# An eight-sequence attention and FFN layer on one core: the opening recast in split form, and b2 moved from the down projection to VectorE

## The edit

- The inputs of the first projection are loaded in halves on two issuing engines, and its matmuls go by halves; six warming matmuls instead of eight.
- Sequence 1 is projected in split form from `u1_f`, with `split_u(1)` on ScalarE and GpSimd.
- The opening's lists of ScalarE, VectorE and GpSimd are put in another order; on GpSimd the rests of w2 (1 to 3), of wo and of the tables now stand between the wait for `z` of sequence 1 and `add_bo(1)`.
- The selector matmul and what prepared it are gone. b2 is loaded to all 128 partitions, and VectorE adds gate times b2 to `x1` in two operations for each sequence, between `make_gate` and `residual2`.

```diff
@@ sync
-            sp.dma_start(u_f[:, :, :], uT[0]).then_inc(ld_u, 16)
-            sp.dma_start(wqkv_f[:, 0, :], wqkvT[:, 0, :]).then_inc(ld_wqkv[0], 16)
+            for k in range(KD):
+                sp.dma_start(u_f[:, k, :], uT[0][:, k, :]).then_inc(ld_u0[k], 16)
...
+            sp.dma_start(b2_rows[:, :], b2.partition_broadcast(P)).then_inc(ld_b2, 16)
@@ tensor
+            def project32_k():
+                for k in range(KD):
+                    pe.wait_ge(ld_u0[k], 16)
+                    pe.wait_ge(ld_wk[k], 16)
+                    for e in range(KD):
+                        last = pe.matmul(projected(0, 0, e), wqkv_f[:, 0, k * D + e * P:k * D + (e + 1) * P],
+                                         u_f[:, k, :], start=k == 0, stop=k == KD - 1)
...
             def ffn_down_hi(s, t, mid, pairs=range(NG)):
-                pe.wait_ge(w2_hi_done, NG)
-                pe.wait_ge(w2_lo_done, NG)
-                pe.wait_ge(b2_set, 1)
-                pe.wait_ge(sel_set, 1)
...
+                        if s == t == 0:
+                            pe.wait_ge(w2_hi_done, f // 2 + 1)
+                            pe.wait_ge(w2_lo_done, f // 2 + 1)
...
-                pe.matmul(FFN[t][:, 0, :], sel[:, :], b2_hi[:, :], start=False, stop=True).then_inc(ffn_ready, 1)
...
-            keep_warm(bank[2], 8)
+            keep_warm(bank[2], 6)
+            project32_k()
+            project32(1)
             filters(0)
             transpose_kv(0)
             filters(1)
             forward32(0)
-            for e in range(KD):
-                project32(0, 2, e)
-            for m in range(2):
-                for e in range(KD):
-                    project32(1, m, e)
+            project32(2)
+            project(1, which=(0, 1))
+            project(1, which=(2,), parts=(0,))
             inverse(0)
-            project32(1, 2, 0)
-            project32(1, 2, 1)
+            project(1, which=(2,), parts=(1,))
             attention_out32(0)
@@ vector
+            def raise_x1(s):
+                dve.wait_ge(gate_ready, s + 2)
+                dve.wait_ge(x1T_ready, s + 1)
+                dve.wait_ge(score_ready, 2 * (s + 1) + 2)
...
+                for t in range(NT):
+                    dve.scalar_tensor_tensor(out=x1[s % 2][:, t, :], in0=b2_rows[:, :], scalar=gate[:, t:t + 1],
+                                             in1=x1[s % 2][:, t, :], op0=ALU.mult, op1=ALU.add).then_inc(x1_raised, 1)
...
                 make_gate(i)
+                raise_x1(i)
...
+            residual1(0)
             shifted(1, 1)
-            residual1(0)
-            set_b2()
             filter_products(1, 0)
+            split_x1T(0)
             filter_products(1, 1)
-            split_x1T(0)
@@ gpsimd
             rest_wqkv(0)
+            split_u(1)
             rest_wqkv(1)
             rest_wqkv(2)
-            rest(tab_hi_done, tab_lo[:, :], tables[:, 0:2 * P], tab_hi[:, :], tab_lo_done)
-            pool.wait_ge(ld_bo, 16)
-            add_bo(0)
             add_products(0, 0)
             add_products(0, 1)
             pool.wait_ge(z_ready, 2)
+            pool.wait_ge(ld_bo, 16)
+            add_bo(0)
             rest_w1(0)
             rest_w1(1)
             split_u(2)
             rest_w1(2)
+            deviation(0, 0, x1_ready, 0)
             rest_w1(3)
-            rest(wo_hi_done, wo_lo[:, :], wo_f[:, :], wo_hi[:, :], wo_lo_done)
             rest_w2(0)
-            rest_w2(1)
-            deviation(0, 0, x1_ready, 0)
-            rest_w2(2)
             add_products(1, 0)
             add_products(1, 1)
             pool.wait_ge(z_ready, 4)
+            rest_w2(1)
+            rest_w2(2)
             rest_w2(3)
+            rest(wo_hi_done, wo_lo[:, :], wo_f[:, :], wo_hi[:, :], wo_lo_done)
+            rest(tab_hi_done, tab_lo[:, :], tables[:, 0:2 * P], tab_hi[:, :], tab_lo_done)
             add_bo(1)
             schedule(pool, body, start=1)
```

More of the change, by code:

```diff
@@ L75, in program @@
         bo = sb("bo", [P, D])
[L76 to L79, removed]
+        b2_rows = sb("b2_rows", [P, D])
         warm = sb("warm", [P, P])
-        sel = sb("sel", [P, P], f32r)
         ssm = sb("ssm", [P, NT, D])
@@ L138, in program @@
         ld_tab, ld_cols, ld_b2, ld_rw = sem("ld_tab"), sem("ld_cols"), sem("ld_b2"), sem("ld_rw")
-        ld_wqkv = [sem(f"ld_wqkv{n}") for n in range(3)]
+        ld_wqkv = [None] + [sem(f"ld_wqkv{n}") for n in (1, 2)]
         ld_bo, ld_wo, ld_w1, ld_w2, ld_ssm = sem("ld_bo"), sem("ld_wo"), sem("ld_w1"), sem("ld_w2"), sem("ld_ssm")
         ld_u, ld_x, stored = sem("ld_u"), sem("ld_x"), sem("stored")
-        zeroed, ones_set = sem("zeroed"), sem("ones_set")
+        zeroed = sem("zeroed")
         tab_hi_done, tab_lo_done = sem("tab_hi_done"), sem("tab_lo_done")
@@ L148, in program @@
         w2_hi_done, w2_lo_done = sem("w2_hi_done"), sem("w2_lo_done")
-        b2_hi_done, b2_lo_done, b2_set = sem("b2_hi_done"), sem("b2_lo_done"), sem("b2_set")
-        sel_set, warm_set = sem("sel_set"), sem("warm_set")
+        warm_set = sem("warm_set")
+        x1_raised = sem("x1_raised")
         cols_set = sem("cols_set")
@@ L153, in program @@
         ld_u1 = sem("ld_u1")
+        ld_u0 = [sem(f"ld_u0_{n}") for n in range(KD)]
+        ld_wk = [sem(f"ld_wk{n}") for n in range(KD)]
         edge_step, edges_set = sem("edge_step"), sem("edges_set")
@@ L183, in program @@
         shift_done = [sem("shift1_done"), sem("shift2_done")]
-        started = [(u_hi_done, FILL), (u_lo_done, FILL), (kvT_lo_done, FILL),
+        started = [(u_hi_done, 1), (u_lo_done, 1), (kvT_lo_done, FILL),
                    (y2_hi_done, 1), (y2_lo_done, 1), (r2_ready, 2), (score_ready, 2), (h_lo_done, NG), (ffn_ready, 2), (gate_ready, 1), (tanh_done, 1),
@@ L236, in _ @@
         def _(sp):
-            sp.dma_start(u_f[:, :, :], uT[0]).then_inc(ld_u, 16)
-            sp.dma_start(wqkv_f[:, 0, :], wqkvT[:, 0, :]).then_inc(ld_wqkv[0], 16)
+            for k in range(KD):
+                sp.dma_start(u_f[:, k, :], uT[0][:, k, :]).then_inc(ld_u0[k], 16)
             sp.dma_start(cols[:, :], cols_in).then_inc(ld_cols, 16)
-            sp.dma_start(wqkv_f[:, 1, :], wqkvT[:, 1, :]).then_inc(ld_wqkv[1], 16)
+            sp.dma_start(skip[:, :], drow).then_inc(ld_ssm, 16)
             sp.dma_start(tables[:, :], tables_in).then_inc(ld_tab, 16)
-            sp.dma_start(skip[:, :], drow).then_inc(ld_ssm, 16)
-            sp.dma_start(ssm[:, :, :], ssmT).then_inc(ld_ssm, 16)
+            sp.dma_start(u1_f, uT[1]).then_inc(ld_u1, 16)
             sp.dma_start(wqkv_f[:, 2, :], wqkvT[:, 2, :]).then_inc(ld_wqkv[2], 16)
-            sp.dma_start(u1_f, uT[1]).then_inc(ld_u1, 16)
             for done, one in started:
@@ L249, in load_u @@
             def load_u(s):
-                sp.wait_ge(u_hi_done, s)
-                sp.wait_ge(u_lo_done, s)
-                if s == FILL:
+                if s == 2:
                     sp.wait_ge(qkv_ready, 3)
+                else:
+                    sp.wait_ge(u_hi_done, s)
+                    sp.wait_ge(u_lo_done, s)
                 sp.dma_start(u_f[:, :, :], uT[s]).then_inc(ld_u, 16)
@@ L275, in _ @@
             sp.dma_start(wo_f[:, :], woT).then_inc(ld_wo, 16)
-            sp.wait_ge(zeroed, 1)
-            sp.dma_start(b2_f[0:1, :], b2).then_inc(ld_b2, 16)
-            sp.dma_start(b2_f[32:33, :], b2).then_inc(ld_b2, 16)
             sp.dma_start(w2_f[:, :], w2).then_inc(ld_w2, 16)
@@ L313, in tab, with project32, project @@
                 return tab_hi[:, n * P:(n + 1) * P], tab_lo[:, n * P:(n + 1) * P]
[L315 to L324, removed]
-                for k in range(KD):
[L326 to L333, removed]
+            def project32_k():
+                for k in range(KD):
+                    pe.wait_ge(ld_u0[k], 16)
[3 more added lines that the diff above has]
+                                         u_f[:, k, :], start=k == 0, stop=k == KD - 1)
+                        if k == KD - 1:
+                            last.then_inc((half_ready, qkv_ready)[e], 1)
+            def project32(m):
+                pe.wait_ge(ld_wqkv[m], 16)
+                for e in range(KD):
+                    for k in range(KD):
+                        last = pe.matmul(projected(0, m, e), wqkv_f[:, m, k * D + e * P:k * D + (e + 1) * P],
+                                         u_f[:, k, :], start=k == 0, stop=k == KD - 1)
+                    if e == 0 and m < 2:
+                        last.then_inc(half_ready, 1)
+                last.then_inc(qkv_ready, 1)
+            def project(s, which=range(3), parts=range(KD)):
                 for m in which:
                     pe.wait_ge(u_hi_done, s + 1)
-                    if s == FILL:
+                    if s == 1:
                         pe.wait_ge(wqkv_hi_done, m + 1)
@@ L346, in project @@
                             pe.wait_ge(gelu_done, NG * (s - FILL))
-                    for e in range(KD):
+                    for e in parts:
```

(65 more changed lines are left out.)

## The program it belongs to

```python
q, k, v = (u @ W.T + b for W, b in ((Wq, bq), (Wk, bk), (Wv, bv)))   # 256x256 weights
q, k = conv3(q), conv3(k)                    # depthwise, three causal taps
kv = k * v
y = irfft(rfft(kv, 2L) * rfft(ssm, 2L))[:L] + kv * D_skip
x1 = layernorm(u + (y * q) @ Wo.T + bo)
gate = sigmoid(x1 @ router_weight + router_bias)
h = gelu(x1 @ w1 + b1)                       # 256 -> 1024
out = layernorm(x1 + gate * (h @ w2 + b2))   # 1024 -> 256
```

## Baseline

| | |
|---|---|
| median of 3 runs | 197.07 us (196.98 to 198.67) |
| the profiled execution's own time | 196.69 us |
| its span | 194.7 us, granted TensorE clock 0.997 |
| TensorE busy | 184.9 us, 95% of the span |
| VectorE busy | 156.7 us, 80% |
| GpSimd busy | 109.2 us, 56% |
| ScalarE busy | 102.8 us, 53% |
| chain that ended last | PE 79%, DVE 9%, issue 5%, ACT 3%, POOL 2% |
| longest wait of TensorE | 2.0 us, for `x1` of sequence 0, before the transposes at 31.32 us |

### One profiled run, no edit

How to read it: one execution, slowest core, us unless ns; L and a number is a source line. 1 busy time by engine, 2 the same in 40 slices (tenths; PEclk the granted TensorE clock), 3 DMA queues, 4 the chain that set the end, 5 groups by cost and what they waited for, 6 DMA issues and landing times.

```text
span 194.7 us, 4149 instructions
## 1 busy us (share of the span) xinstructions
PE 184.9 (95%) x1452; PEld 179.5 (92%) x1452; DVE 156.7 (80%) x392; ACT 102.8 (53%) x239; POOL 109.2 (56%) x119
## 2 busy tenths in 40 slices
PE   7999995999999999999999999999999989999990
PEld 7787995999999999999999999999999989998990
DVE  2669799949998689959997799959996899547853
ACT  3668725682527913694537823693547725741800
POOL 1495999793746736663836645663836345941111
PEclk9999999999999999999999999999999999999998
DMA  6993020000300050000500050000200030010101
GB/s 183 349 408 101 3 108 2 3 2 3 108 0 0 2 151 16 3 0 6 156 3 0 7 161 0 0 3 10 97 3 2 3 108 0 0 57 2 54 3 54
DMA packets 7130, 10.57 MB, mean 54 GB/s; under 512 B 707, under 2 KB 5062, under 8 KB 6854
## 3 DMA queue, kind: packets, MB, share of 16 engines
q1 hardware_dynamic: 7110, 10.31, 16.1%
HBM read 8.21 MB, written 2.10 MB: 53 GB/s over the span
## 4 chain that ended last, share of the span: by engine, by line
PE 79%; DVE 9%; issue 5%; ACT 3%; POOL 2%; POOLq 0%; DVEq 0%; ACTq 0%
PE bank L300 13%; PE bank L439 8%; PE bank L443 8%; PE bank L440 8%; PE bank L380 7%; PE bank L304 7%; PE bank L488 6%; PE bank L489 6%; PE bank L497 6%; PE bank L326 3%; PE bank L431 2%; PE bank L310 2%; DVE acc L749 2%; PE bank L398 1%; POOL rstd L1022 1%
## 5 line engine op out<-in xcount | busy, mean ns | idle before, releaser
L632 ACT ACTIVATE h_f<-bank,cols 128x256 f32<-128x256 f32 x64 | 30.8, 487 | 33.5 <-PE bank L443 33.4
L1015 POOL TENSOR_TENSOR h_lo<-h_f,h_hi 128x512 fp32r<-128x512 f32 x28 | 37.0, 1328 | 11.3 <-ACT h_hi L634 10.5
L1022 POOL TENSOR_TENSOR rstd<-var_eps,mhalf 128x2 f32<-128x2 f32 x15 | 11.0, 734 | 44.4 <-DVE var_eps L831 44.4
L439 PE MATMUL bank<-x1T_hi,w_hi 128*128 128x256 f32 x128 | 33.5, 287 | 0.5 <-ACT x1T_hi L622 0.5
L440 PE MATMUL bank<-x1T_hi,w_lo 128*128 128x256 f32 x128 | 32.8, 281 | 0.0
L488 PE MATMUL bank<-w_hi,h_hi 128*128 128x256 f32 x128 | 32.6, 292 | 0.0
L489 PE MATMUL bank<-w_lo,h_hi 128*128 128x256 f32 x128 | 31.6, 282 | 0.0
L634 ACT ACTIVATE h_hi<-bank,cols 128x256 fp32r<-128x256 f32 x56 | 27.6, 493 | 0.0
L749 DVE SCALAR_TENSOR_TENSOR acc<-bank,cols,acc 128x255 f32<-128x255 f32 (+1 forms) x64 | 26.5, 472 | 0.1
L439 PEld LDWEIGHTS bank<-x1T_hi,w_hi 128*128 128x128 f32 x128 | 24.1, 188 | 0.9 <-ACT x1T_hi L622 0.9
L488 PEld LDWEIGHTS bank<-w_hi,h_hi 128*128 128x128 f32 x128 | 24.1, 188 | 0.4 <-DVE h_hi L898 0.2
(11 more groups left out here) (113 smaller groups left out, 460.8 us busy)
## 6 DMA issues: line engine op xcount, KB each, us to landing
x_f<-u_in SPq DMA_DIRECT2D x8, 256.0 KB, 2.9
w_f<-w_in SPq DMA_DIRECT2D x2, 1024.0 KB, 7.2
u_f<-uT_in SPq DMA_DIRECT2D x7, 256.0 KB, 3.0
out<-r SPq DMA_DIRECT2D x7, 256.0 KB, 3.2
wqkv_f<-wqkvT_in SPq DMA_DIRECT2D x3, 256.0 KB, 2.9
tables<-tables_in SPq DMA_DIRECT2D x1, 320.0 KB, 4.3
ssm<-ssmT_in SPq DMA_DIRECT2D x1, 256.0 KB
h_f<-uT_in SPq DMA_DIRECT2D x1, 256.0 KB, 4.6
```

Source lines behind the costliest of these rows:

```text
L439: pe.matmul(hid(s, g)[:, j, :], w1_hi[:, fs[k]], x1T_hi[:, k, :], start=k == 0, stop=False)
L632: last = act.activation(h_f[:, g, j, :], hid(s, g)[:, j, :], ACT.Gelu_apprx_tanh, bias=bias)
L1015: pool.tensor_tensor(h_lo[:, 2 * g:2 * g + 2, :], h_f[:, g, :, :], h_hi[:, 2 * g:2 * g + 2, :], ALU.subtract).then_inc(h_lo_done, 1)
```

## A guess before measuring

TensorE was taken to bound the bodies, without gaps, and VectorE to be tightest at the transitions. Opening +1.5, transitions +5.2 and selectors elsewhere -0.6 gave about +6 us, so 203.0 us, range 198.0 to 206.0.

## On the chip

New time over old: 1.046, so slower.

The changed kernel takes 206.65 us (206.1 to 206.97, five runs) against 197.07 us: ratio 1.046, 95% interval 1.042 to 1.050. It is slower by 9.6 us, 0.65 us beyond the predicted range. The profiled execution has a span of 204.8 us (194.7 before) and a granted clock of 0.98.

The account below looks back on a forecast made before the run.

Parts of the forecast that it names:

- both places of the loss: TensorE waiting in four transitions between bodies, 5.2 us, and in the first down projection, 1.5 us beyond the opening's gain.
- z comes about 2 us sooner: In the opening, z of sequence 1 was to be ready about 2 us earlier than in the kernel before.
- ends near 46: In the opening, the last h_lo was to end near 46 us instead of 43.90, behind about 4.5 us of added GpSimd work.
- the opening is lost and some 1.5 us more: TensorE's wait in the first down projection was to use up the opening's gain and cost some 1.5 us more.
- The pair on VectorE: At the end of a body, VectorE's two new SBUF-only operations beside GpSimd's x_f addition: 1.8 us, not 0.8.
- Each of four transitions: TensorE was to wait about 1.3 us in each, 5.2 us in all, partly offset by the selectors already counted there.
- The slack: Between VectorE's end of x1T_lo and TensorE's use of it: about 0.7 us, of which the selectors' absence takes 0.24 us.
- The selector matmuls: Sixteen taken off TensorE, at 0.12 us each in bodies without gaps: 1.9 us.
- The sum: +1.5 us opening, +5.2 us transitions, -0.6 us selectors outside the four transitions: about +6 us.
- The forecast gain of about 3 us ahead of the transposes of sequence 0: In the opening, split products for sequence 1 and earlier residual and moments were to start the x1 transposes some 3 us sooner.
- The way to a faster kernel: VectorE's pair at 0.4 us per operation and an early-finished opening keeping 3 us: about 194 us; faster by over 1%: 0.15.

Follow-up runs that it names:

- the b2 part: The kernel before with only the selector matmuls replaced by VectorE's two gate-times-b2 operations, its opening unchanged: 201.09 us, ratio 1.018.

## Looking back

### Why the prediction was wrong

The direction and both places of the loss were as forecast; the size was not: 203.0 us (198.0 to 206.0) was forecast and 206.65 us measured. Nor was the order of the two causes: the transitions were put at 5.2 us and the opening at 1.5 us, and the opening lost more. The main cause of the measured outcome is GpSimd's work list in the opening: with its four added items cut to almost nothing the kernel took 201.47 us, 5.2 us less. The second is that the two new VectorE operations meet GpSimd's addition: with that addition held back the kernel took 202.80 us, 3.85 us less.

**The failed step is the opening: "z comes about 2 us sooner", the last h_lo "ends near 46", "the opening is lost and some 1.5 us more".** z came 0.7 us later, `h_lo` ended at 48.87 us, and the next sequence's transposes came 6.7 us late: the term of 1.5 us was 5.2 us too small. The list itself was sized well: about 4.5 us forecast, 4.9 us measured for the added rests, which stretched the time from z to the last `h_lo` by 4.3 us (8.59 us before, 12.85 us after). Two things were missed.

First, z of sequence 1. The first half of the q projection of sequence 1 now stands before the inverse transform and needs its bank back from VectorE's convolution taps, for which TensorE waits 1.7 us. And `split_x1T` now stands between the two filter products, so that GpSimd's sum behind them comes later (33.51 us, 32.80 before) and meets VectorE's first subtraction for z, which took 1.39 us instead of 0.80:

```profile
33.83 0.80 DVE L801 TENSOR_TENSOR z<-MA 128x512 f32<-128x512 f32 x1
```

```profile
33.95 1.39 DVE L799 TENSOR_TENSOR z<-MA 128x512 f32<-128x512 f32 x1
```

With both places taken back the filter products began 0.8 us sooner, z came 1.6 us sooner and the time fell by 1.5 us. The further 1.4 us that TensorE waited for a bank behind the moved `split_x1T` stands beside this chain: z is not made from the matmuls that waited.

Second, the waits for `h_lo` also cost clock: the granted clock was 0.57 to 0.58 from 46 to 54 us, and from the output projection of sequence 1 to the next transposes (44.42 to 51.70 us before, 49.53 to 58.36 us after) TensorE needed 8.8 us instead of 7.3. Without the backlog the clock stayed full. The Trainium skill, TensorE: Matmul & The Clock Gate, "What's actually happening", tells of two levels, 1.2 and 2.4 GHz, chosen by the engine's recent activity; the trace agrees, with matmuls 0.21 us apart at 50 us and 0.12 us apart at 55 us, behind a stretch broken by four waits.

The other steps:

- **The pair on VectorE was put at 1.8 us, because it reads SBUF only and falls beside GpSimd's x_f addition.** Right: 1.79 us, and 0.88 us with GpSimd held. By the Trainium skill, SBUF — State Buffer, "Who interferes with whom", a VectorE instruction with two SBUF inputs contends with a GpSimd instruction that reads SBUF, and one with at most one SBUF input, outside the two-port modes, does not. The trace agrees: one operation of the pair took 916 ns at the median beside GpSimd and 482 ns with it held, while in the kernel before the two residuals, with one input in PSUM, took only 0.88 us together beside the same addition.
- **Each of four transitions was to make TensorE wait 1.3 us, 5.2 us in all.** Right in number and somewhat high in size: against the kernel with the two operations left out, the four transitions cost 4.3 us, 1.1 us each. The net growth against the kernel before is 3.4 us, as each body is shorter by two selector matmuls. The slack was taken at `x1T_lo` (0.7 us; its rows give 0.79 us), but the waits that the trace shows ended with VectorE's residual.
- **The selector matmuls were counted at 0.12 us each, 1.9 us in all.** In bodies free of waits this held: with the new VectorE operations left out, a body took 21.46 us instead of 21.74.
- **The sum did not use these 1.9 us in full.** It took off only 0.6 us for the selectors outside the four transitions. Eight of the sixteen stand outside, which is 1.0 us, and the eight inside take another 1.0 us off the 5.2 us; so its own terms give +4.8 us and about 202 us. The slip moved the forecast nearer to the measured time, by luck.
- **The forecast gain of about 3 us ahead of the transposes of sequence 0** was 1.04 us. With the two places of the order taken back it was 1.87 us (they start at 29.45 instead of 31.32 us), so the 1.7 us wait explains at most 0.8 us of what was missing; the rest stays open.
- **The way to a faster kernel, the pair fitting between GpSimd's instructions and ScalarE and GpSimd finishing early,** did not happen in the kernel as changed. With GpSimd's addition held back the pair did take 0.88 us together and the transition waits went.

The prices of the two parts do not simply add up. In the old opening the b2 part cost 4.1 us after the gain of the selector matmuls; with those 1.9 us (an estimate from sixteen at 0.12 us) its two operations cost some 6.0 us there. Dropping them from the changed kernel, in which the selectors stay out, saved 4.1 us. One difference is the transition out of the first body: from the transposes of sequence 1 to those of sequence 2 it takes 22.5 us with the b2 part in the old opening and 21.5 us in the changed kernel, where that wait is not seen (21.7 us in the kernel before). So the opening alone cost more than the 5.6 us by which the kernel without the two operations stayed above the kernel before, since that one runs no selectors either. No run tried the new opening with the backlog and TensorE's waits both gone; with the backlog gone the kernel is within 0.4 us of the b2 part in the old opening (201.47 against 201.09 us), so the new opening by itself gained nothing even then.

### What to carry to other kernels

When work is moved off the bounding engine, look at what the receiving engine does just then and where its operands lie: two short VectorE operations with all inputs in SBUF, beside a GpSimd one, took 1.79 us instead of 0.88 us, and one wait on the other side gave nearly all of it back. When start-up work is put in another order on an in-order engine, add up what now stands ahead of the first item that the bounding engine waits for, and check each moved item for what it delays: 4.9 us of added rests stretched the time from z to the last `h_lo` by 4.3 us, and z itself came 0.7 us later. Waits of the bounding engine can cost more than their length, since the matmuls behind them may run at half clock. And a wait's length is not its price: judge it by the distance between the same event in two bodies, with and without it.

### What the runs showed of the hardware that was not expected

- TensorE's clock fell in a stretch of four short waits with two matmuls between each, from 43.9 us on. It was full in the window from 42 to 46 us, 0.57 from 46 to 50 us and 0.58 from 50 to 54 us, although TensorE was busy for all of the last one. A single wait of 2.0 us in the kernel before, ahead of the transposes of sequence 0, left the clock at 1.00. In all four traces with these four waits the clock falls, in the three in which `h_lo` is in time it stays full. Where it sets in differs: with GpSimd's addition held the clock was 0.85 from 46 to 50 us, 0.50 from 50 to 54 us and 0.80 from 54 to 58 us.
- A GpSimd subtraction on only 8 columns took 0.22 us where its full 512 columns took 1.3 to 1.5 us, so its fixed part is small.
- The gate operation on VectorE, on only 2 columns, took 0.88 us beside GpSimd's `MB` sum and ended when that did (81.92 and 81.89 us); its fastest was 0.16 us. The kernel before shows the same (75.38 and 75.36 us).
- VectorE's z subtraction took 1.39 us in the changed kernel's opening, beside GpSimd's sum, instead of 0.80 us in the kernel before: the same meeting in an operation that the change did not touch.
